# DLRM interaction tower: the last unit's gram steps ahead of the previous unit's layers

### What does this kernel compute?

```python
e = jnp.stack([tbl_0[ids[:, 0]], ..., tbl_25[ids[:, 25]]], axis=1)
combined = jnp.concatenate([dense[:, None, :], e], axis=1)
interactions = jnp.einsum('bfd,bgd->bfg', combined, combined)
iu, ju = jnp.triu_indices(27, k=1)
z = jnp.concatenate([dense, interactions[:, iu, ju]], axis=1)
h = jnp.concatenate([z, dense], axis=1)                # 2048 x 607
h = jnp.maximum(h @ W_top1 + b_top1, 0.0)              # 512
h = jnp.maximum(h @ W_top2 + b_top2, 0.0)              # 256
y = h @ W_top3                                         # 1
```

### Which lines change?

In the last unit TensorE does gram step, transposes, gram step, transposes, then one of the four blocks of the previous unit's layer 1, then both gram steps of tile 1, and then the other three blocks. `keep_busy` goes from behind everything, with 54 transposes, to between layers 1 and 2 of the previous unit, with 12. That unit's layer 3 moves into the last unit's tower, behind its layer 1. The write of tile 1's grams is issued by ScalarE instead of SyncE, ten of the fifteen reads of tile 1 by ScalarE (seven before) and the others by SyncE. The copy of tile 0's pairs to the high part goes from ScalarE to VectorE.

```diff
--- before.py
+++ after.py
@@ -153,6 +153,7 @@
         s_pairs_tile_1 = [sem(f"s_pairs_tile_1_{c}") for c in range(ZC)]
         pairs_hi_done = sem("pairs_hi_done")
         pairs_cut = sem("pairs_cut")
+        tile_0_hi = sem("tile_0_hi")
         dense_hi_done = sem("dense_hi_done")
         dense_cut = sem("dense_cut")
         l1_full = sem("l1_full")
@@ -226,6 +227,16 @@
                           bass.AP(scratch.tensor, f * FX * R + t * FX * Q + (f + step) * Q,
                                   [[FX * R + Q, n], [32 * FX * R, J], [1, Q]])).then_inc(semaphore, 16)
 
+        def write_last(eng, t):
+
+            for b in range(2):
+                eng.wait_ge(gp_free[b], (U - 1) * TILES + t + 1)
+            src = last_gram(t).rearrange("p f q -> p (f q)")
+            at = t * FX * Q
+            eng.dma_start(bass.AP(scratch.tensor, at, [[FX * R, P], [1, F * Q]]), src).then_inc(s_scratch, 16)
+            eng.dma_start(bass.AP(scratch.tensor, at + F * Q, [[FX * R, P], [1, STEP * Q]]),
+                          src[:, 0:STEP * Q]).then_inc(s_scratch, 16)
+
         def last_gram(t):
 
             return flat(gram[:, :, :])[:, t * F * Q:(t + 1) * F * Q].rearrange("p (f q) -> p f q", q=Q)
@@ -237,7 +248,8 @@
         FLOAT_OF_1 = {2: 3, 5: 4}
         PIECE_ORDER = [0, 2, 1, 3, 4, 5]
         PAIRS_AFTER = 7
-        WARM = 54
+        BY_ACT = 10
+        WARM = 12
         assert NC == 5
 
         block = ctx.enter_context(nc.Block())
@@ -302,27 +314,16 @@
                 for read in READS:
                     read_step(sp, read)
 
-            def write_last(t):
-                for b in range(2):
-                    sp.wait_ge(gp_free[b], (U - 1) * TILES + t + 1)
-                if t == 0:
-                    for c in range(ZC):
-                        sp.wait_ge(s_pairs[c], (U - 1) * READS_OF[c] * 16)
-                src = last_gram(t).rearrange("p f q -> p (f q)")
-                at = t * FX * Q
-                sp.dma_start(bass.AP(scratch.tensor, at, [[FX * R, P], [1, F * Q]]), src).then_inc(s_scratch, 16)
-                sp.dma_start(bass.AP(scratch.tensor, at + F * Q, [[FX * R, P], [1, STEP * Q]]),
-                             src[:, 0:STEP * Q]).then_inc(s_scratch, 16)
-
             def last_unit():
-                write_last(0)
+                for c in range(ZC):
+                    sp.wait_ge(s_pairs[c], (U - 1) * READS_OF[c] * 16)
+                write_last(sp, 0)
                 sp.wait_ge(pairs_cut, U - 1)
                 sp.wait_ge(s_scratch, U * 32)
                 for read in READS:
                     read_last(sp, read, 0, s_pairs[read[3]])
-                write_last(1)
                 sp.wait_ge(s_scratch, (U + 1) * 32)
-                for read in READS[0::2]:
+                for read in READS[BY_ACT:]:
                     read_last(sp, read, 1, s_pairs_tile_1[read[3]])
 
             sp.dma_start(flat(idx[:, :, :]), ids).then_inc(s_idx, 16)
@@ -460,12 +461,15 @@
                 nc.vector.tensor_tensor(dense_lo[:, :], src, dense_hi[:, :].bitcast(fp32), ALU.subtract).then_inc(dense_cut, 1)
 
             def cut_tile_0():
-                dve.wait_ge(pairs_hi_done, U)
+                for c in range(ZC):
+                    dve.wait_ge(s_pairs[c], U * READS_OF[c] * 16)
+                nc.vector.tensor_copy(of_tile(pairs_hi, slice(0, ZC), 0), of_tile(pairs, slice(0, ZC), 0)).then_inc(tile_0_hi, 1)
+                dve.wait_ge(tile_0_hi, 1)
                 nc.vector.tensor_tensor(of_tile(pairs_lo, slice(0, ZC), 0), of_tile(pairs, slice(0, ZC), 0),
                                         of_tile(pairs_hi, slice(0, ZC), 0).bitcast(fp32), ALU.subtract)
 
             def cut_tile_1(c):
-                dve.wait_ge(pairs_hi_done, U + c + 1)
+                dve.wait_ge(pairs_hi_done, U + c)
                 nc.vector.tensor_tensor(of_tile(pairs_lo, slice(c, c + 1), 1), of_tile(pairs, slice(c, c + 1), 1),
                                         of_tile(pairs_hi, slice(c, c + 1), 1).bitcast(fp32), ALU.subtract
                                         ).then_inc(pairs_cut, 1)
@@ -596,11 +600,6 @@
                 wait(act, l1_full, 2 * u)
                 copy(flat(pairs_hi[0:ZP + 1, :, :]), flat(pairs[0:ZP + 1, :, :])).then_inc(pairs_hi_done, 1)
 
-            def cut_tile_0():
-                for c in range(ZC):
-                    act.wait_ge(s_pairs[c], U * READS_OF[c] * 16)
-                copy(of_tile(pairs_hi, slice(0, ZC), 0), of_tile(pairs, slice(0, ZC), 0)).then_inc(pairs_hi_done, 1)
-
             def cut_tile_1(c):
                 act.wait_ge(s_pairs_tile_1[c], READS_OF[c] * 16)
                 copy(of_tile(pairs_hi, slice(c, c + 1), 1), of_tile(pairs, slice(c, c + 1), 1)).then_inc(pairs_hi_done, 1)
@@ -609,6 +608,7 @@
                 for m in range(M1):
                     act.wait_ge(l1_full, 2 * (U - 1) + m + 1)
                     nc.scalar.activation(h_hi[:, m, :], last_1[m][:, 0:N], ACT.Relu).then_inc(h_hi_done, 1)
+                result(U - 2)
                 for a in range(M2):
                     act.wait_ge(l2_full, U + a)
                     nc.scalar.activation(h2[:, a, :], last_2[a][:, 0:N], ACT.Relu, bias=b2[:, a:a + 1]).then_inc(h2_done, 1)
@@ -654,18 +654,18 @@
                 if u + 1 == U:
                     gram_out(u, 0, 0)
                     turned(u, 1, 2)
-                    hidden_1(u - 1, 0)
                     gram_out(u, 0, 1)
                     turned(u, 1, 3)
+                    gram_out(u, 1, 0)
+                    gram_out(u, 1, 1)
+                    act.wait_ge(s_scratch, U * 32)
+                    write_last(act, 1)
+                    hidden_1(u - 1, 0)
                     hidden_1(u - 1, 1)
-                    gram_out(u, 1, 0)
+                    act.wait_ge(s_scratch, (U + 1) * 32)
+                    for read in READS[:BY_ACT]:
+                        read_last(act, read, 1, s_pairs_tile_1[read[3]])
                     hidden_2(u - 1)
-                    gram_out(u, 1, 1)
-                    result(u - 1)
-                    cut_tile_0()
-                    act.wait_ge(s_scratch, (U + 1) * 32)
-                    for read in READS[1::2]:
-                        read_last(act, read, 1, s_pairs_tile_1[read[3]])
                     for c in range(ZC):
                         cut_tile_1(c)
                     break
@@ -796,6 +796,7 @@
                                      pairs_hi[rows, c, :], pairs_lo[rows, c, :], False, c == ZC - 1)
                         if c == ZC - 1:
                             last.then_inc(l1_full, 1)
+                layer_3(U - 2)
                 for k in range(M1):
                     pe.wait_ge(h_cut, 2 * (U - 1) + k + 1)
                     for a in range(M2):
@@ -813,7 +814,7 @@
                         if k == M2 - 1:
                             last.then_inc(l3_full, 1)
 
-            def layer_1(u, a):
+            def layer_1(u, a, gram_between=False):
                 if a == 0:
                     pe.wait_ge(w_lo_done, PIECES)
                     pe.wait_ge(dense_cut, u + 1)
@@ -821,9 +822,11 @@
                     wait(pe, h2_done, u * M2)
                 else:
                     wait(pe, y_done, u)
-                for i in range(2):
-                    last = block_1(u, 2 * a + i)
-                last.then_inc(l1_full, 1)
+                block_1(u, 2 * a)
+                if gram_between:
+                    grams(u + 1, 1, 0)
+                    grams(u + 1, 1, 1)
+                block_1(u, 2 * a + 1).then_inc(l1_full, 1)
 
             def layer_2(u):
                 pe.wait_ge(h_cut, 2 * u + 2)
@@ -860,16 +863,13 @@
                 if u + 1 == U:
                     grams(u, 0, 0)
                     turn(u, 1, 2)
-                    layer_1(u - 1, 0)
                     grams(u, 0, 1)
                     turn(u, 1, 3)
+                    layer_1(u - 1, 0, gram_between=True)
                     layer_1(u - 1, 1)
-                    grams(u, 1, 0)
+                    keep_busy()
                     layer_2(u - 1)
-                    grams(u, 1, 1)
-                    layer_3(u - 1)
                     last_dense()
-                    keep_busy()
                     break
                 grams(u, 0, 0)
                 if u:
```

### Where does the old version spend its time?

One profiled execution on the slowest core, in us unless ns is written; L12 is line 12 of the kernel. 1 busy time (PEld: TensorE's weight loads), 2 busy tenths in 40 slices (PEclk: granted clock), 3 DMA queues, 4 the chain that ended last, 5 costly groups with the idle time before them and its releaser, 6 DMA issues.

```text
span 366.3 us, 14625 instructions
## 1 busy us (share of the span) xinstructions
PE 335.7 (92%) x6359; PEld 319.4 (87%) x6359; DVE 197.3 (54%) x729; ACT 214.9 (59%) x310; POOL 254.7 (70%) x260
## 2 busy tenths in 40 slices
PE   3977747899999998999999999999999999998997
PEld 1976636798889988999999999999999998998996
DVE  5989931694537753288138833485328813870111
ACT  5596644666528753676537863766467663765422
POOL 6788877777777777777777777777777777783000
PEclk9999975999999999999999999999999999999999
DMA  7966592656326642555326532555245522621330
GB/s 214 262 172 182 160 261 86 211 145 183 84 72 208 164 114 66 184 124 148 87 73 222 178 85 68 196 142 144 61 163 151 156 55 68 213 72 33 92 98 1
DMA packets 34564, 49.38 MB, mean 135 GB/s; under 512 B 19780, under 2 KB 21700, under 8 KB 34501
## 3 DMA queue, kind: packets, MB, share of 16 engines
q1 hardware_dynamic: 25536, 31.82, 28.4%
q0 software_dynamic: 8064, 16.53, 17.4%
q10 hardware_dynamic: 901, 0.11, 0.2%
HBM read 37.93 MB, written 10.49 MB: 132 GB/s over the span
## 4 chain that ended last, share of the span: by engine, by line
PE 80%; POOL 10%; issue 5%; DMA 2%; ACT 1%; DVE 1%
PE op L731 38%; PE wp L739 17%; PE gp L759 13%; POOL emb L385 10%; PE tp L748 7%; PE gp L787 2%; PE wp L841 2%; DMA emb<-in_tbl,idx 2%; DMA idx<-in_ids 1%; DVE hot L426 0%; PE op L772 0%; PE wp L811 0%; ACT embT L533 0%; PE gp L772 0%; DVE pairs_lo L480 0%
## 5 line engine op out<-in xcount | busy, mean ns | idle before, releaser
L385 POOL DMA_INDIRECT emb<-in_tbl,idx x252 | 253.8, 1007 | 78.3 <-issue 76.2
L426 DVE TENSOR_SCALAR hot<-idx_hot 125x256 fp32r<-125x256 f32 x656 | 152.8, 304 | 62.4 <-PE op L731 57.0
L731 PE MATMUL op<-hot,tab_hi 125*128 125x256 f32 x640 | 164.6, 295 | 5.3 <-DVE hot L426 4.4
L731 PE MATMUL op<-hot,tab_lo 125*128 125x256 f32 x640 | 159.4, 287 | 0.0
L731 PEld LDWEIGHTS op<-hot,tab_hi 125*128 125x128 f32 x640 | 124.5, 195 | 7.7 <-DVE hot L426 5.9
L731 PEld LDWEIGHTS op<-hot,tab_lo 125*128 125x128 f32 x640 | 124.7, 195 | 0.0
L533 ACT ACTIVATE embT<-tp 128x512 f32<-128x512 f32 x64 | 81.6, 1274 | 2.8 <-PE tp L748 2.8
L533 ACT ACTIVATE embT<-op 128x256 f32<-128x256 f32 x82 | 57.3, 702 | 38.7 <-PE op L731 36.1
L533 ACT ACTIVATE gram<-gp 128x432 f32<-128x432 f32 x32 | 30.2, 944 | 56.8 <-PE gp L759 50.4
L759 PE MATMUL gp<-embT 128*32 128x27 f32 x4096 | 55.2, 197 | 7.2 <-issue 4.2
L759 PEld LDWEIGHTS gp<-embT 128*32 128x32 f32 x4096 | 46.4, 111 | 16.6 <-issue 11.2
(11 more groups left out here) (121 smaller groups left out, 287.6 us busy)
## 6 DMA issues: line engine op xcount, KB each, us to landing
idx_hot<-in_ids_hot SPq DMA_DIRECT2D x35, 256.0 KB
scratch<-gram SPq DMA_DIRECT2D x7, 864.0 KB
emb<-in_tbl,idx POOLq DMA_INDIRECT x252
scratch<-gram SPq DMA_DIRECT2D x7, 416.0 KB
spare<-scratch SPq DMA_DIRECT2D x77, 27.0 KB
gram<-in_tbl SPq DMA_DIRECT2D x4, 448.0 KB
emb<-in_tbl SPq DMA_DIRECT2D x4, 448.0 KB
spare<-in_tbl SPq DMA_DIRECT2D x4, 448.0 KB
```

The source lines that it names most:

```text
L385: nc.gpsimd.indirect_dma_start(emb[t][:, f, :], None, tables[f], bass.IndirectOffsetOnAxis(ap=idx[:, u * TILES + t, f:f + 1], axis=0),).th ...
L426: last = nc.vector.tensor_scalar(hot[n % 2][:, c, :], ids_of, float(c), None, ALU.is_equal)
L731: last = nc.tensor.matmul(op[n % 2][:, 0:N], part[:, at:at + D], hot[n % 2][:, c, :], start=(c == 0 and part is hi), stop=(c == VC - 1 and ...
```

### How fast was the old version?

| | before |
|---|---|
| median of 3 runs | 370.81 us (367.92 to 372.52) |
| profiled execution | 368.06 us, span 366.3 us |
| TensorE matmuls busy | 335.7 us, 92% of the span |
| ScalarE busy | 214.9 us, 59% |
| VectorE busy | 197.3 us, 54% |
| GpSimd busy | 254.7 us, 70% |
| mean granted TensorE clock | 0.981 |

### What was predicted before the run?

TensorE was taken to bound the last unit: tower start 5.4 us earlier, less nearly all of layer 3's 0.98 us, net 4.4 us of 370.81, giving 366.4 us; range 363.0 to 369.8, holding 8 times in 10.

### Faster or slower?

Run time went up by 1.3%.

| | before | after |
|---|---|---|
| median of 5 runs | 370.08 us (367.92 to 372.52) | 377.15 us (372.93 to 378.66) |
| ratio after/before | | 1.0128, 95% interval 1.0077 to 1.0178 |
| profiled execution | 368.06 us, span 366.3 us | 372.93 us, span 370.9 us |
| mean granted TensorE clock | 0.981 | 0.972 |

The ratio leaves disturbed runs out, the medians do not. The changed kernel is about 1.3% slower, 4.7 us. The profiled execution is its fastest.

A forecast was written before the change was run, and what follows sets the result against it.

The forecast's parts named there:

- the copy then ends near 341.2 us: Last unit: with 4.2 us and 2.9 us of products moved away, the last gram copy ends near 341.2, not 348.26 us.
- TensorE's own work decides: Start of the last unit's tower: TensorE's work, no longer data, sets it, at about 350.3 instead of 355.71 us.
- Layer 3 in the tower: Last-but-one unit's layer 3, 0.98 us, between the tower's layers 1 and 2, costs nearly all of that.
- The named way to slower: Tile 0 reads and tile 1 write fight for DMA; chunks after 350 us, TensorE idles, clock drops: about 373 us.

### Why was the prediction wrong?

The prediction said 366.4 us, 1.2% faster; the measured ratio is 1.0128 (1.0077 to 1.0178), 1.3% slower.

**The step that failed: "the copy then ends near 341.2 us".** The prediction took the 7.1 us of the 60 moved products off the former end of the last gram copy, 348.26 us, as if the gram steps kept their 1.25 us each, and so had the last step done some 9.6 us behind the first. In the changed kernel it was 16.53 us, and 16.60 us before, and the copy ended at 350.18 us: taking 60 of the 72 products of layers 1 and 2 from between the steps bought nothing. TensorE ran out of instructions. Four gaps of 1.50, 2.31, 0.81 and 2.43 us, in which it waited for nothing that the profile shows, come every 252 to 256 matmul and load records, and each ends 1.2 to 1.4 us behind a transfer of 16 KB on the instruction queue. A gram step is 256 records in 1.3 us; the gaps' ends were 3.84, 5.15 and 3.73 us apart. Layers 1 and 2, with 24 records in 1.4 us of a block, had filled that time for free; now they stand behind the last gram step and cost their full length.

That this is the main cause, and not the order of ScalarE or the moved transfers, is shown by three runs together. With half of the last unit's dot products left out, so that a gram step is 128 records but still lasts 1.13 us instead of 1.22, the changed order reached the end of the last gram step 9.51 us behind the first (14.74 in the former order with the same omission) and was 0.9% faster than the former order. With TensorE's order changed alone, and the write and reads of tile 1 left as they were, the gaps came back with 7.08 us. With 27 large matmuls, 6.7 us of work, put between the gram steps, the gaps shrank from 7.05 to 2.75 us and the ratio stayed at 1.0142, so TensorE had been waiting there and not working.

One run came out otherwise. With one block of layer 1 behind each of the four gram steps the gaps were expected to fall under 2.5 us; they came to 5.52 us, 3.38 us of it in one gap, whose packet of instructions came late, when the write of tile 0's dot products had all but landed. In all six profiles of the new orders that have gaps on both sides of that write, the ends of these gaps were 5.15 to 6.95 us apart, and those of the others 3.45 to 4.01 us. So a transfer seems to hold up a packet, but no run isolates that. In the changed kernel it would bear on the third gap alone, 0.81 of the 7.05 us.

The Trainium skill, page "Runtime: NRT & Kernel Launch", section "Instruction fetch mechanics", says that instructions are streamed in blocks of 16 KiB, 256 of them, and that crossing a boundary is "mostly hidden". The trace agrees with the block (16.4 KB a packet, a gap every 252 to 256 records), and not with the second part where small matmuls follow each other: 7.05 us were seen.

**"TensorE's own work decides" the start of the tower.** It would have, with the instructions there: the last gram step to the end of the span took 21.76 us, and the prediction's own times give 21.6 (copy ends at 341.2, less the 0.91 us that it lasts, and a span 4.4 us under 366.3). With the record count halved it is 21.81. What came behind the gram steps was sized rightly; it was only added to 16.5 us instead of 9.6.

**Layer 3 in the tower, "nearly all of 0.98 us".** It took 0.79 us on the chain. Right.

**The named way to slower: transfers late, TensorE idle, lower clock, 373 us.** The clock did fall, from the upper to the lower level, after TensorE had stood still for 1.50 and 2.31 us with 1.5 us of work in between; but what it had idled for was instructions, and it fell among the gram steps, not ahead of the tower. Twelve products took 2.33 us instead of 1.41; in a second profile, where the clock was low for longer, the 36 products behind the last gram step took 5.99 us instead of 4.46. The tower did not wait for late chunks, as this way had it, so that its 373 us lies near the measured times is luck.

**The account.** From the first gram step of the last unit to the end of the span, the two profiles of the changed kernel give 38.3 and 40.0 us, the kernel before 35.6: 2.7 to 4.4 us of the measured 4.7. The rest lies ahead of the last unit, where TensorE's program is unchanged. The first gram step of the last unit began anywhere from 330.2 to 338.1 us in eight profiles; in the second profile of the changed kernel it began earlier than in the kernel before. Whether the change has any share in that stays open.

### What carries over to other kernels?

Count TensorE's instructions, not only their time: where matmuls are small, the stream of instructions has a rate of its own, here 256 records in some 3.5 to 3.8 us, and long matmuls among the small ones are then nearly free. Before moving work out from between small matmuls, multiply the records that will follow each other by that rate and compare with the time that they take. A gap put down to "issue" that returns after about the same number of records is the sign of it, and halving the records in both orders tells it from a wait that does not depend on their number.

### What did the runs show of the hardware?

- TensorE's instructions came in packets of 16.4 KB, some 256 matmul and load records; work resumed 1.2 to 1.5 us behind the end of a packet's transfer, which itself took 0.9 to 1.4 us.
- Where a write of 640 KB to HBM fell between two gaps the next packet came late: the ends of the gaps were then 5.15 to 6.95 us apart instead of 3.45 to 4.01, in two profiles at the upper clock throughout (5.74 and 6.80). No run separates the write from what else stood there.
- 27 matmuls of 512 columns, 6.7 us of work, put among the bunched gram steps, moved the end of the last gram step by 0.8 us.
- The granted clock fell to its lower level after gaps of 1.50 and 2.31 us with 1.53 us of work in between, and did not where the same stretch was filled with large matmuls, though gaps of 1.03 and 1.53 us were left.
